# Forming spectral blocks on two half-array row tiles, six banks in turn

**Profile.** How to read it: one execution, slowest core, us unless ns; L and a number is a source line. 1 busy time by engine, 2 the same in 40 slices (tenths; PEclk the granted TensorE clock), 3 DMA queues, 4 the chain that set the end, 5 groups by cost and what they waited for, 6 DMA issues and landing times.

```text
span 4244.6 us, 156438 instructions
## 1 busy us (share of the span) xinstructions
PE 3786.9 (89%) x65721; PEld 2122.1 (50%) x65721; DVE 1487.1 (35%) x3482; ACT 1533.8 (36%) x5573; POOL 545.6 (13%) x567
## 2 busy tenths in 40 slices
PE   6898988899989999999896888988888988888988
PEld 3565655554668888888552333333333333333333
DVE  5665655655456666666139600000000000000000
ACT  3454444442145555554001332323232333223332
POOL 1000000010023333333422000000000000000000
PEclk9999999999999999999997899999999999999999
DMA  5000000012321111112410000000000000000000
GB/s 90 1 2 17 2 17 17 2 38 106 116 70 31 36 34 34 36 31 58 143 38 0 0 3 8 7 6 8 8 6 8 7 6 8 8 6 8 7 6 9
DMA packets 186401, 109.97 MB, mean 26 GB/s; under 512 B 121968, under 2 KB 173816, under 8 KB 183490
## 3 DMA queue, kind: packets, MB, share of 16 engines
q1 hardware_dynamic: 182956, 88.40, 8.7%
q0 software_dynamic: 2896, 13.64, 0.9%
HBM read 59.13 MB, written 42.14 MB: 24 GB/s over the span
## 4 chain that ended last, share of the span: by engine, by line
PE 70%; ACT 13%; issue 10%; DVE 4%; DMA 2%; SPq 1%; DVEq 0%; POOL 0%; ACTq 0%; POOLq 0%
PE bank L802 20%; ACT WORK L981 12%; PE bank L711 9%; PE bank L694 9%; PE bank L613 8%; PE bank L743 4%; PE bank L675 3%; PE bank L806 3%; PE bank L540 2%; PE bank L626 2%; PE bank L595 2%; PE bank L583 2%; PE bank L602 1%; PE bank L555 1%; PE bank L780 1%
## 5 line engine op out<-in xcount | busy, mean ns | idle before, releaser
L806 PE MATMUL bank<-spread_w 128*32 128x512 f16 x12544 | 1269.4, 386 | 0.0
L802 PEld LDWEIGHTS bank<-WORK,WT 128*32 128x32 f32 x25088 | 501.9, 109 | 1131.1 <-ACT WORK L981 1052.1
L981 ACT ACTIVATE WORK<-bank 128x4 f32<-128x4 f32 x3136 | 545.0, 174 | 1247.8 <-PE bank L802 1247.8
L802 PE MATMUL bank<-WORK,WT 128*32 128x4 f32 x25088 | 778.4, 184 | 209.0 <-issue 48.7
L1314 DVE COPY WORK<-bank 112x512 f32<-112x512 f32 x28 | 19.4, 692 | 1763.4 <-PE bank L790 1763.4
L1228 DVE COPY G<-bank 128x512 f32<-128x512 f32 x784 | 505.1, 686 | 253.3 <-PE bank L694 247.6
L950 ACT COPY G<-bank 128x512 f32<-128x512 f32 x784 | 421.8, 589 | 368.9 <-PE bank L694 368.6
L694 PE MATMUL bank<-V_c,M_st 118*128 118x128 f16 x6272 | 420.9, 220 | 7.2 <-POOL V_c L447 5.8
L711 PE MATMUL bank<-G,E 128*32 128x128 f32 x12544 | 422.5, 276 | 0.5 <-issue 0.5
L694 PEld LDWEIGHTS bank<-V_c,M_st 118*128 118x128 f16 x6272 | 353.0, 98 | 86.0 <-issue 83.0
L806 PEld LDWEIGHTS bank<-spread_w 128*32 128x32 f16 x12544 | 378.5, 100 | 0.0
(11 more groups left out here) (185 smaller groups left out, 3397.0 us busy)
## 6 DMA issues: line engine op xcount, KB each, us to landing
u_freq_d<-u_f POOLq DMA_DIRECT2D x16, 784.0 KB, 4.3
u_in<-u_freq_d SPq DMA_DIRECT2D x49, 256.0 KB, 3.0
y_freq_d<-y_out SPq DMA_DIRECT2D x196, 64.0 KB, 1.6
y_in<-y_freq_d SPq DMA_DIRECT2D x16, 784.0 KB
A<-in_x_dram SPq DMA_DIRECT2D x4, 1568.0 KB, 20.2
x_parked_d<-X SPq DMA_DIRECT2D x4, 1568.0 KB, 5.9
X<-x_parked_d SPq DMA_DIRECT2D x4, 1568.0 KB, 9.1
out_dram<-WORK SPq DMA_DIRECT2D x28, 224.0 KB, 2.5
```

Of the source, the lines that this page charges most:

```text
L802: mm = pe.matmul(bank[s][o:o + C // 4, B * t:B * t + B], WT[:, WV_R, o:o + C // 4], prev, start=False, stop=True, skip_group_check=True)
L806: pe.matmul(bank[6][o:o + C // 4, :], filler[:, o:o + C // 4], filler[:, 0:512], start=True, stop=True, skip_group_check=True)
L981: act.activation(ys[:, s, B * t:B * t + B], bank[s][:, B * t:B * t + B], ACT.Sigmoid).then_inc(y_ready, 1)
```

**Timings so far.**

| | value |
|---|---|
| median of 3 runs | 4258.96 us (4238.39 to 4263.16) |
| profiled execution | 4246.43 us, span 4244.6 us |
| spectral loop, forming and applying | from 1218.3 to about 2012 us of the span |
| TensorE matmul busy in 1400 to 1600 us | 200.0 of 200 us, granted clock 1.00 |
| VectorE, ScalarE, GpSimd busy there | 135.6, 106.9, 76.1 us |
| one ScalarE copy of a bank to G (L950) | 589 ns |

**Reference program.**

```python
Vf = jnp.fft.rfft(phi, n=n, axis=0)
Uf_p = jnp.fft.rfft(u, n=n, axis=1)
Uf_m = jnp.fft.rfft(u * sgn3, n=n, axis=1)
U_plus = jnp.fft.irfft(Vf[None, :, :, None] * Uf_p[:, :, None, :], n=n, axis=1)[:, :sl]
U_minus = jnp.fft.irfft(Vf[None, :, :, None] * Uf_m[:, :, None, :], n=n, axis=1)[:, :sl]
U_minus = U_minus * sgn[None, :, None, None]
...
out = jnp.einsum('btkd,k,kde->bte', U_plus, s, Mpp)
out = out + jnp.einsum('btkd,k,kde->bte', U_minus, s, Mpm)
```

**Patch.** Blocks 0 to 11 of each chunk are formed by two matmuls per channel, one for each parity, with 54 rows of weights at row 0 or row 64 and 64 moving columns; parity 0 goes to a bank that ScalarE evacuates and parity 1 to one for VectorE. Blocks 12 to 15 keep the full-array form. Six banks (three for each evacuator) are used in turn, the two output banks move to 6 and 7, and forming and applying alternate in groups of three or two blocks. The copy of the output bank goes from VectorE to ScalarE.

```diff
+HALVES = 12
+GROUPS = [(0, 1, 2), (3, 4, 5), (6, 7, 8), (9, 10, 11), (12, 13), (14, 15)]
+LANE = [k % 3 if k < HALVES else k % 2 for k in range(E_BLOCKS)]
+USED_BEFORE = [k - 3 if 3 <= k < 14 else k - 2 if k >= 14 else (k - 2, k - 2, k - 5)[k] for k in range(E_BLOCKS)]
...
             def form(c, s, k):
-                if not (isinstance(c, int) and c == 0 and k < 2):
-                    pe.wait_ge(g_kept_a, E_BLOCKS * c + k - 1)
-                    pe.wait_ge(g_kept_v, E_BLOCKS * c + k - 1)
+                if not (isinstance(c, int) and USED_BEFORE[k] < 0):
+                    pe.wait_ge(g_kept_a, E_BLOCKS * c + USED_BEFORE[k] + 1)
+                    pe.wait_ge(g_kept_v, E_BLOCKS * c + USED_BEFORE[k] + 1)
                 for x in range(E_BLOCK):
-                    mm = pe.matmul(bank[2 * (k % 2) + x // 4][:, 4 * PART * (x % 4):4 * PART * (x % 4 + 1)], M_st[0:64 + ROWS, E_BLOCK * k + x, :],
-                                   V_c[s][0:64 + ROWS].rearrange("p a l f -> p (a l f)"), start=True, stop=True)
...
+                    if k < HALVES:
+                        for par, signal in enumerate((formed_a, formed_v)):
+                            rows = slice(64 * par, 64 * par + ROWS)
+                            mm = pe.matmul(bank[3 * par + LANE[k]][:, 2 * PART * x:2 * PART * (x + 1)], M_st[rows, E_BLOCK * k + x, :],
+                                           V_c[s][rows, par].rearrange("p l f -> p (l f)"), start=True, stop=True)
+                            if x == E_BLOCK - 1:
+                                mm.then_inc(signal, 1)
+                    else:
+                        mm = pe.matmul(bank[3 * (x // 4) + LANE[k]][:, 4 * PART * (x % 4):4 * PART * (x % 4 + 1)],
+                                       M_st[0:64 + ROWS, E_BLOCK * k + x, :],
+                                       V_c[s][0:64 + ROWS].rearrange("p a l f -> p (a l f)"), start=True, stop=True)
...
-                    for k in range(0, E_BLOCKS, 2):
-                        form(c + 1, 1 - s, k)
-                        form(c + 1, 1 - s, k + 1)
-                        apply(c, s, k)
-                        apply(c, s, k + 1)
+                    for group in GROUPS:
+                        for k in group:
+                            form(c + 1, 1 - s, k)
+                        for k in group:
+                            apply(c, s, k)
...
-                g = G[s].rearrange("p l f r e -> p (l f r) e")
+                g, even = [x.rearrange("p l f r e -> p (l f r) e") for x in (G[s], G[s][:, 0:2])]
                 for k in range(E_BLOCKS):
                     act.wait_ge(formed_a, E_BLOCKS * c + k + 1)
-                    act.copy(g[:, :, E_BLOCK * k:E_BLOCK * k + 4],
-                             bank[2 * (k % 2)][:, :].rearrange("p (e n) -> p n e", e=4)).then_inc(g_kept_a, 1)
+                    o, n = (even, E_BLOCK) if k < HALVES else (g, 4)
+                    act.copy(o[:, :, E_BLOCK * k:E_BLOCK * k + n],
+                             bank[LANE[k]][:, :].rearrange("p (e n) -> p n e", e=n)).then_inc(g_kept_a, 1)
+                    if k == 1 and not (isinstance(c, int) and c < 2):
+                        keep_product(c - 2, s)
+
+            def keep_product(c, s):
+                act.wait_ge(applied, c + 1)
+                if not (isinstance(c, int) and c < 2):
+                    act.wait_ge(y_stored[s], 32 * (c - s))
+                act.copy(y_out[s][:, :], bank[6 + s][:, :]).then_inc(y_kept, 1)
...
                     dve.wait_ge(formed_v, E_BLOCKS * c + k + 1)
-                    dve.tensor_copy(g[:, :, E_BLOCK * k + 4:E_BLOCK * k + E_BLOCK],
-                                    bank[2 * (k % 2) + 1][:, :].rearrange("p (e n) -> p n e", e=4)).then_inc(g_kept_v, 1)
-                    if k == 1 and not (isinstance(c, int) and c < 2):
-                        keep_product(c - 2, s)
+                    o, n, at = (odd, E_BLOCK, 0) if k < HALVES else (g, 4, 4)
+                    dve.tensor_copy(o[:, :, E_BLOCK * k + at:E_BLOCK * k + at + n],
+                                    bank[3 + LANE[k]][:, :].rearrange("p (e n) -> p n e", e=n)).then_inc(g_kept_v, 1)
```

More of the change, by code:

```diff
@@ L688, in form @@
             def form(c, s, k):
-                if not (isinstance(c, int) and c == 0 and k < 2):
-                    pe.wait_ge(g_kept_a, E_BLOCKS * c + k - 1)
-                    pe.wait_ge(g_kept_v, E_BLOCKS * c + k - 1)
+                if not (isinstance(c, int) and USED_BEFORE[k] < 0):
+                    pe.wait_ge(g_kept_a, E_BLOCKS * c + USED_BEFORE[k] + 1)
+                    pe.wait_ge(g_kept_v, E_BLOCKS * c + USED_BEFORE[k] + 1)
                 for x in range(E_BLOCK):
-                    mm = pe.matmul(bank[2 * (k % 2) + x // 4][:, 4 * PART * (x % 4):4 * PART * (x % 4 + 1)], M_st[0:64 + ROWS, E_BLOCK * k + x, :],
-                                   V_c[s][0:64 + ROWS].rearrange("p a l f -> p (a l f)"), start=True, stop=True)
-                    if x == 3:
-                        mm.then_inc(formed_a, 1)
-                mm.then_inc(formed_v, 1)
+                    if k < HALVES:
[9 more added lines that the diff above has]
+                                       V_c[s][0:64 + ROWS].rearrange("p a l f -> p (a l f)"), start=True, stop=True)
+                        if x % 4 == 3:
+                            mm.then_inc(formed_a if x == 3 else formed_v, 1)
             def apply(c, s, k):
@@ L710, in apply @@
                         left = E_st[s][:, 4 * j + g, r, LPH - 1 - l:2 * LPH - 1 - l]
-                        mm = pe.matmul(bank[4 + s][32 * j:32 * j + 32, g * C:(g + 1) * C],
+                        mm = pe.matmul(bank[6 + s][32 * j:32 * j + 32, g * C:(g + 1) * C],
                                        left.rearrange("p m b n -> p (m b n)"), G[s][:, l % 2 * 2 + l // 2, 4 * j + g, r, :],
@@ L829, in _ @@
                 act.sem_inc(signal, ONE)
+            act.sem_inc(y_kept, TWO)
             act.wait_ge(c_loaded, 16 * 12)
@@ L946, in keep_blocks @@
                     act.wait_ge(applied, c - 1)
-                g = G[s].rearrange("p l f r e -> p (l f r) e")
+                g, even = [x.rearrange("p l f r e -> p (l f r) e") for x in (G[s], G[s][:, 0:2])]
                 for k in range(E_BLOCKS):
                     act.wait_ge(formed_a, E_BLOCKS * c + k + 1)
-                    act.copy(g[:, :, E_BLOCK * k:E_BLOCK * k + 4],
-                             bank[2 * (k % 2)][:, :].rearrange("p (e n) -> p n e", e=4)).then_inc(g_kept_a, 1)
-            for s in range(2):
-                keep_blocks(s, s)
-            with act.Fori(1, CHUNKS // 2) as i:
+                    o, n = (even, E_BLOCK) if k < HALVES else (g, 4)
[8 more added lines that the diff above has]
+                act.copy(y_out[s][:, :], bank[6 + s][:, :]).then_inc(y_kept, 1)
+            for c in range(4):
+                keep_blocks(c, c % 2)
+            with act.Fori(2, CHUNKS // 2) as i:
                 for s in range(2):
@@ L958, in _ @@
             keep_blocks(CHUNKS - 1, 0)
+            keep_product(CHUNKS - 2, 1)
+            keep_product(CHUNKS - 1, 0)
             norm(2, 0)
@@ L994, in _ @@
                 dve.sem_inc(signal, ONE)
-            dve.sem_inc(y_kept, TWO)
             count = [0]
@@ L1224, in keep_blocks @@
                     dve.wait_ge(applied, c - 1)
-                g = G[s].rearrange("p l f r e -> p (l f r) e")
+                g, odd = [x.rearrange("p l f r e -> p (l f r) e") for x in (G[s], G[s][:, 2:4])]
                 for k in range(E_BLOCKS):
                     dve.wait_ge(formed_v, E_BLOCKS * c + k + 1)
-                    dve.tensor_copy(g[:, :, E_BLOCK * k + 4:E_BLOCK * k + E_BLOCK],
-                                    bank[2 * (k % 2) + 1][:, :].rearrange("p (e n) -> p n e", e=4)).then_inc(g_kept_v, 1)
-                    if k == 1 and not (isinstance(c, int) and c < 2):
-                        keep_product(c - 2, s)
[L1233 to L1242, removed]
+                    o, n, at = (odd, E_BLOCK, 0) if k < HALVES else (g, 4, 4)
+                    dve.tensor_copy(o[:, :, E_BLOCK * k + at:E_BLOCK * k + at + n],
+                                    bank[3 + LANE[k]][:, :].rearrange("p (e n) -> p n e", e=n)).then_inc(g_kept_v, 1)
+            for s in range(2):
+                keep_blocks(s, s)
+            with dve.Fori(1, CHUNKS // 2) as i:
                 for s in range(2):
@@ L1245, in _ @@
             keep_blocks(CHUNKS - 1, 0)
-            keep_product(CHUNKS - 2, 1)
-            keep_product(CHUNKS - 1, 0)
             for n in range(LPH * B):
```

**Estimate beforehand.** The prediction took TensorE's streams to bound the spectral loop: forming 4.8, applying 6.6 and changes 1.9 us make 13.3 us a chunk, 2.8 less, 134 us over 48 chunks. It forecast 4130 us, range 4090 to 4205.

**Outcome.** Slower: a run takes 3.5% more time than it did.

| | before | after |
|---|---|---|
| median | 4254.47 us | 4400.51 us (4394.83 to 4404.2, 4 runs) |
| ratio after / before | | 1.0347, 95% interval 1.0311 to 1.0382 |
| span of the profiled execution | 4244.6 us | 4401.4 us |
| first to last VectorE copy of G | 1219.4 to 2003.4 us: 784 us | 1224.1 to 2146.1 us: 922 us |
| TensorE matmul busy, 1400 to 1600 us | 200.0 us, clock 1.00 | 160.4 us, clock 0.90 |

The kernel became 3.5% slower. The loop accounts for nearly all of it: 138 of the 157 us of span. TensorE, always busy in the loop before, is idle a fifth of it now.

The account below looks back on a forecast made before the run.

Parts of the forecast that it names:

- the two row tiles would run side by side: In forming, the half matmuls of the two parities overlap on two row tiles: 0.26 us a block instead of 0.43.
- four fewer changes between forming and applying save 0.6 us a chunk: On TensorE, 12 changes between forming and applying instead of 16 a chunk, 0.16 us each, cost 1.9 us.
- evacuation would not take over: VectorE's three copies, 2.07 us, fit a group of about 2.35 us; ScalarE's extra copy can cost a tenth of a microsecond.
- The sum of 13.3 us a chunk: TensorE's time for a chunk in the spectral loop: forming 4.8 us, applying 6.6, changes 1.9; 2.8 us less than before.
- The strongest way to a slower kernel: In forming, the two tiles' weight loads do not overlap, 53.5 ns each: 5.1 us more a chunk; slower 0.06.

**Why the prediction was wrong.**

The prediction was 4130 us, from a chunk of 13.3 instead of 16.1 us; measured were 4400.51. The main cause: the change lengthened TensorE's loop from 1,606 to 1,990 instructions, its code no longer stayed on the chip between iterations, and TensorE waited for its own instructions. The jump back to the loop's start took a median of 3.73 us instead of 0.21, and further gaps came at fixed places, multiples of 256 instructions apart. Code comes in packets of 16.4 KB; one packet is taken here as 256 instructions and called a code block.

Two experiments carry this. The kernel before, with nothing but its loop written out twice as long, went from 4250.45 to 4319.92 us. And the changed kernel with 45 matmuls ahead of its loop whose results are not used, which shift the loop by 90 instructions from nine code blocks to eight, took 4330.36 us. With a quarter of the applying left out as well, which brings the loop to seven code blocks with all its half-array blocks (those formed by two matmuls per channel), it took 4052.36 us. That is 278 us less, 197 us more than the streams left out are worth (49 chunks of about 1.65 us).

| kernel | instructions in the loop | code blocks spanned | packets fetched for each jump back | jump back, median | first to last copy of G |
|---|---|---|---|---|---|
| before | 1,606 | 7 | 0 | 0.21 us | 784 us |
| change, no half-array blocks | 1,606 | 7 | 0 | 0.21 us | 763 us |
| change, 4 half-array, shifted | 1,734 | 7 | 0 | 0.21 us | 726 us |
| change, 12, a quarter of the applying left out, shifted | 1,734 | 7 | 0 | 0.21 us | 580 us |
| change, 8 half-array | 1,862 | 8 | 9 | 3.52 us | 887 us |
| change, 12, shifted by 90 instructions | 1,990 | 8 | 9 | 3.45 us | 874 us |
| the change, 12 half-array | 1,990 | 9 | 10 | 3.73 us | 922 us |
| before, written out for four chunks | 3,210 | 13 | 14 | 3.37 us | 840 us |

The packets are those of the instruction queue between the first and the last jump back, over 23 jumps, 11 in the last row. Every loop that spans eight code blocks or more fetches one more than it spans for each jump; those that span seven fetch none. The spans are worked out from the place of the gaps in the changed kernel and from the instructions that each kernel has more or less in the loop and ahead of it. Packets, jumps and copies are read from the profiled executions; that of the kernel shifted by 90 instructions was the slowest of its five (4350.41 us).

Point by point:

- **That the two row tiles would run side by side: right.** The 48 weight loads of three half-array blocks took 0.76 us at their best, 14 ns apart ((0.76 - 0.10) / 47), so a block took about 0.25 us, where 0.26 was forecast. Three full-array blocks took 1.34 us for 24 loads, 0.45 each, where the prediction had 0.43.
- **That four fewer changes between forming and applying save 0.6 us a chunk: right in kind.** With the new grouping and no half-array block the kernel took 4228.15 us against 4250.45, 22 us or 0.46 us for each of 48 chunks.
- **That evacuation would not take over: right, though it was not free.** In the changed kernel the profile has TensorE wait 0.4 us of 400 for ScalarE and never for VectorE. With a quarter of the applying left out a chunk took 11.67 us, without a gap over 0.26 us. But there three half-array blocks took 0.79 to 0.95 us instead of 0.76, with pauses of up to 0.2 us before a block's first load, where the program waits for the copies: about 0.4 us a chunk.
- **The sum of 13.3 us a chunk: right for the streams, wrong for the kernel.** The fastest groups of the changed kernel give 4 x 2.25 + 2 x 2.0 = 13.0 us, and with the pauses for the copies 13.4; a chunk took 19.1 us (38.1 us an iteration of two). The step that failed is the sum itself: it took TensorE's streams as the only thing that bounds the loop, and had no term for the supply of its instructions, which the change raises from 803 in 16.1 us to 995 in a hoped 13.
- **The strongest way to a slower kernel, at 4475 us, named the wrong mechanism.** It had the weight loads of the tiles fail to overlap. They did overlap; that the time, 4400.51 us, came out in its direction is chance.

The lost 6.1 us a chunk (19.1 - 13.0) have three parts. The gaps that nothing in the profile releases, less the regular 0.20 us of each of some 126 groups, sum to 114 - 25 = 89 us in 400, or 4.2 us a chunk. In an iteration read in the timeline they were 3.78 us at the jump back, 2.11 us after 28 loads of its first group, and up to 1.47 us further on. Streams at the lower clock behind the first two cost about 0.9 us a chunk: in that iteration the forming of three blocks took 1.42 us (0.74 + 0.68) instead of 0.76, and the applying of three blocks 2.33 us at a granted clock of 0.50 instead of 1.25 at 1.00. The rest, about 1 us, is not settled; the pauses for the copies are part of it.

The Trainium skill, "Runtime: NRT & Kernel Launch", section "Instruction fetch mechanics", states that TensorE's instruction memory holds 128 KiB, refilled in blocks of 16 KiB, that crossing a block is mostly hidden, and that a taken branch to a target outside the current window of two pages makes the engine wait for a fetch. The block size and the wait at the jump agree with the rows here (16.4 KB a packet; a median of 3.73 us). That crossing is hidden holds for the kernel before written out (no gap over 0.39 us inside an iteration) and not for the denser half-array code (1.47 us). The sizes do not decide it as stated: loops within seven such blocks, more than two pages, jumped back in 0.21 us, and loops within eight, 128 KiB, were fetched again. A reading that would fit both is that a block behind the loop's end is fetched too, which leaves room for seven of the eight. The packets, one more than the blocks spanned, agree with it, but no run tests it.

What stays open: the full change with code short enough to stay, nothing left out, was not run. From 13.0 to 13.4 us a chunk one may estimate 4250 - 48 x (16.1 - 13.0), about 4100 us, to about 4120 us. Nor is it shown that the code blocks spanned set the limit rather than the number of instructions: the loops that stayed have up to 1,734, those that did not 1,862 and more, and no loop of one length was placed on both sides of the limit. Why eight code blocks do not stay was not tried either.

**What to carry to other kernels.**

Count the instructions of a hot loop on TensorE before splitting matmuls into smaller ones: a load and a matmul each, twice that in f32 (256 f32 matmuls of the program are 512 loads and 512 matmuls in the trace), and the waits. Here a loop in seven blocks of 256 instructions jumped back in 0.21 us, and one in eight or more took over 3 us for each jump, with further gaps where the code is dense. In a profile the signs are traffic of the instruction queue inside the loop, a jump at its end that takes microseconds, gaps released by "issue" at the same instruction in each iteration, and breaks in the middle of a stream that has no wait. If the code is just too long, use the cheaper form for fewer blocks, and try another place for the loop's start: four half-array blocks in code that stayed took 4185.12 us, twelve in code that did not 4400.51. The kernel with four was shifted as well, by 214 instructions; whether it would have stayed without that was not tried.

**What the runs showed of the hardware that was not expected.**

- The address of a loop matters: 90 instructions ahead of an untouched loop took the kernel from 4400.51 to 4330.36 us. The first block of code no longer ended 60 instructions into the loop, where it had cost a second gap, 2.11 us in the iteration read; over the 23 iterations of the trace those gaps sum to 51 us.
- For each jump back, a loop whose code did not stay fetched one packet of 16.4 KB more than the code blocks that it spans: 10 for nine, 9 for eight, 14 for thirteen.
- Load-and-matmul pairs on two row tiles, f16, 128 weight columns and 64 moving columns, were issued 14 ns apart, full-array ones with 128 moving columns 54 ns apart ((1.34 - 0.10) / 23).
- Behind gaps of 3.78 and 2.11 us the granted clock was 0.50, the lower level of 1.2 GHz, and applying three blocks took 2.33 us there instead of 1.25.
